# Rank counting of a top-2 expert choice: from GpSimd, behind VectorE's comparisons, to VectorE itself

**Profile.** The page is one execution under the profiler, slowest core; times in us unless marked ns, Lnnn a source line. Parts: engine busy times, 40 slices in busy tenths (PEclk is TensorE's granted clock), DMA queues, the critical chain, the costliest instruction groups (busy, mean ns, idle before and its releaser), DMA issues.

```text
span 1599.7 us, 23763 instructions
## 1 busy us (share of the span) xinstructions
PE 1525.1 (95%) x7633; PEld 642.2 (40%) x7633; DVE 1054.3 (66%) x1385; ACT 1230.7 (77%) x1551; POOL 1316.6 (82%) x1208
## 2 busy tenths in 40 slices
PE   6989969999999999999999999999999999999997
PEld 5985433333333333333333333333333333333433
DVE  7106568777777777777777776667766677777532
ACT  3334627788888888888888888888888888888883
POOL 1006786889999999999999998888988989998766
PEclk9997969999999999999999999999999999999999
DMA  3005420101111111111111121111221111100112
GB/s 135 0 1 127 130 70 9 32 9 30 30 37 30 31 30 37 30 31 30 37 47 47 47 68 52 52 52 31 72 52 37 33 28 30 31 14 14 34 41 60
DMA packets 79686, 68.38 MB, mean 43 GB/s; under 512 B 34832, under 2 KB 74832, under 8 KB 79056
## 3 DMA queue, kind: packets, MB, share of 16 engines
q1 hardware_dynamic: 79568, 66.94, 15.0%
HBM read 50.55 MB, written 16.37 MB: 42 GB/s over the span
## 4 chain that ended last, share of the span: by engine, by line
PE 82%; ACT 10%; DVE 4%; issue 3%; POOL 1%; DMA 0%; ACTq 0%; DVEq 0%; POOLq 0%
PE av L838 28%; PE s_ps L826 19%; PE mx_ps L805 9%; ACT probs L1098 9%; PE s_ps L789 8%; PE s_ps L919 3%; PE s_ps L930 3%; PE s_ps L997 2%; PE s_ps L892 2%; PE s_ps L846 2%; PE s_ps L852 2%; DVE tops L604 1%; PE s_ps L878 1%; PE mx_ps L892 1%; DVE sum_ps L632 1%
## 5 line engine op out<-in xcount | busy, mean ns | idle before, releaser
L604 DVE TENSOR_REDUCE tops<-mx_ps 128x2 f32<-128x1024 f32 x512 | 625.5, 1222 | 344.6 <-PE mx_ps L805 341.4
L566 POOL TENSOR_TENSOR sum_hi<-sum_hi,probs 128x512 f32<-128x512 f32 x448 | 572.1, 1277 | 108.4 <-ACT probs L1098 95.6
L1098 ACT ACTIVATE probs<-s_ps 128x1024 f32<-128x1024 f32 x512 | 497.2, 1022 | 165.5 <-PE s_ps L826 107.4
L1126 ACT ACTIVATE s_ps<-shift_t 128x1024 f32<-128x1024 f32 x510 | 515.2, 1024 | 45.1 <-DVE y L653 21.1
L826 PE MATMUL s_ps<-q_s,k_s 64*128 64x512 f32 x2048 | 490.2, 597 | 1.7 <-ACT s_ps L1126 1.3
L838 PE MATMUL av<-probs,v_sb 128*64 128x512 f32 x2048 | 490.9, 600 | 0.0
L805 PE MATMUL mx_ps<-k_hi,q_hi 64*128 64x512 f32 x1024 | 293.4, 569 | 19.3 <-DVE tops L604 17.1
L632 DVE TENSOR_TENSOR sum_ps<-probs,sum_ps 128x512 f32<-128x512 f32 x416 | 287.3, 691 | 34.8 <-ACT probs L1098 15.2
L826 PEld LDWEIGHTS s_ps<-q_s,k_s 64*128 64x128 f32 x2048 | 180.2, 185 | 156.1 <-ACT s_ps L1126 109.6
L805 PEld LDWEIGHTS mx_ps<-k_hi,q_hi 64*128 64x128 f32 x1024 | 96.0, 184 | 340.3 <-DVE tops L604 229.8
L838 PEld LDWEIGHTS av<-probs,v_sb 128*64 128x64 f32 x2048 | 132.5, 136 | 249.0 <-issue 232.0
(11 more groups left out here) (120 smaller groups left out, 1155.4 us busy)
## 6 DMA issues: line engine op xcount, KB each, us to landing
xv_c<-xv_dram SPq DMA_DIRECT2D x64, 320.0 KB, 3.1
shift_t<-shift_dram SPq DMA_DIRECT2D x29, 512.0 KB, 5.2
xv_dram<-tok_sb SPq DMA_DIRECT2D x32, 160.0 KB, 1.8
x_sb<-x SPq DMA_DIRECT2D x4, 1024.0 KB, 7.4
x_dram<-x_sb SPq DMA_DIRECT2D x8, 512.0 KB, 5.9
x<-x_dram SPq DMA_DIRECT2D x32, 128.0 KB, 2.3
out<-y SPq DMA_DIRECT2D x64, 64.0 KB, 2.1
acc_dram<-acc SPq DMA_DIRECT2D x4, 640.0 KB, 3.5
```

Of the source, the lines that this page charges most:

```text
L566: e.tensor_tensor(a, a0, x, ALU.add).then_inc(hi_added, 1)
L604: v.tensor_reduce(tops[:, u % 2, i, c, :], mx_ps[:], AX.X, ALU.max).then_inc(mx_free, 1)
L1098: a(probs[g % PBUF][:], s_pair[pair_of(g)][:], ACT.Exp, scale=SCALE).then_inc(exp_done, 2)
L1126: a(s_pair[pair_of(g)][:], shift_t[u % 2][:].bitcast(F32), ACT.Copy).then_inc(seed_in, 1)
```

**Starting point.**

- time, median of 3 runs: 1600.45 us (1600.16 to 1601.74)
- the profiled execution: 1601.67 us, span 1599.7 us
- TensorE (PE) busy: 1525.1 us, 95%
- TensorE weight loads (PEld): 642.2 us, 40%
- VectorE (DVE) busy: 1054.3 us, 66%
- ScalarE (ACT) busy: 1230.7 us, 77%
- GpSimd (POOL) busy: 1316.6 us, 82%
- granted TensorE clock, mean of the span: 0.985

**Computes.**

```python
x = L0_attn_x                                   # (2, 2048, 256)
x = x + rnn(layernorm(x), Wi, bi, Wh, bh)       # h = tanh(x Wi' + bi + h Wh' + bh)
y = layernorm(x)
x = x + ffn(y)

def ffn(x):                                     # H, DH, E, SEL = 8, 64, 5, 2
    q, k = heads(x @ Wq), heads(x @ Wk)
    gl_v = (x @ Ws).reshape(b, t, h, e)
    wv = _topk_mask(gl_v, SEL) * sigmoid(gl_v)  # the 2 largest of 5 logits
    xv = einsum('btd,edk->btek', x, Wv)
    v = einsum('bthe,btek->bhtk', wv, xv)
    probs = softmax(q @ k.T * DH ** -0.5)
    attn = einsum('bhij,bhjd->bihd', probs, v)
    mask_o = _topk_mask((x @ Wd).reshape(b, t, h, e), SEL)
    return einsum('bthe,bthk,ekd->btd', mask_o, attn, Wo)
```

**Patch.** VectorE issues both rank updates itself behind each comparison, waiting for the end of each instruction before the next one. GpSimd has the mixing of the values only. The waits of `compare` and `choose` on GpSimd's ranks go away, GpSimd no longer waits for `ranks_set`, and the choices of the groups 0, 1 and 2 stand behind the maxima 1, 5 and 9 instead of 2, 7 and (before maximum) 12.

```diff
--- before.py
+++ after.py
@@ -254,7 +254,7 @@
         back, added, norm2_known, norm2 = sems("back", "added", "norm2_known", "norm2")
         tp2, tp2_out, tok, tok_out, stored = sems("tp2", "tp2_out", "tok", "tok_out", "stored")
         xv_stored = sems(*[f"xv_stored{n}" for n in range(TOKBUF)])
-        ranks_set, compared, rank_link, ranked, gates_ready = sems("ranks_set", "compared", "rank_link", "ranked", "gates_ready")
+        ranks_set, gates_ready = sems("ranks_set", "gates_ready")
         measured, norm2_link = sems("measured", "norm2_link")
 
         w_in, wo_in = sems("w_in0", "w_in1"), sem("wo_in")
@@ -476,19 +476,6 @@
                     ins.then_inc(norm2_link, 1)
                     pool.wait_ge(norm2_link, norm_links[0])
 
-                def count_ranks(n):
-
-                    lo, hi = ROUTED[n]
-                    rk = rank[:, :, lo:hi].rearrange("p c j g e -> p c (j g) e")
-                    for d in range(1, E):
-                        pool.wait_ge(compared, (E - 1) * n + d)
-                        for to, operation in ((rk[:, :, :, 0:E - d], ALU.add), (rk[:, :, :, d:E], ALU.subtract)):
-                            ins = e.tensor_tensor(to, to, above[d][:, :, 0:(hi - lo) * H], operation)
-                            links[0] += 1
-                            ins.then_inc(rank_link, 1)
-                            pool.wait_ge(rank_link, links[0])
-                    e.sem_inc(ranked, 1)
-
                 v_links, o_links = [0], [0]
 
                 def linked(ins, semaphore, count):
@@ -565,7 +552,6 @@
                         a0 = a
                     e.tensor_tensor(a, a0, x, ALU.add).then_inc(hi_added, 1)
 
-                pool.wait_ge(ranks_set, E)
                 for n, (lo, hi) in enumerate(PARTS):
                     pool.wait_ge(measured, hi)
                     statistics(e, norm_link, lo, hi - lo)
@@ -573,11 +559,9 @@
                     e.tensor_scalar(less[:, lo:hi], less[:, lo:hi], -1.0, None, ALU.mult).then_inc(norm2_known, 1)
                 pool.wait_ge(back, L)
                 e.memset(wo_sb[0:DH, 2, :], 0.0).then_inc(consts, 1)
-                for n, ts in enumerate(((0, 1), (2,), (3,), (4, 5), ())):
-                    count_ranks(n)
-                    for t in ts:
-                        for part in range(4):
-                            values(t, part)
+                for t in range(6):
+                    for part in range(4):
+                        values(t, part)
                 for g in range(STEPS + BLOCK):
                     p, s = divmod(g, PAIR)
                     u, j = divmod(g, UNIT)
@@ -704,12 +688,12 @@
 
                     lo, hi = ROUTED[n]
                     eng.wait_ge(tok_out, 3 * B * hi)
-                    if n:
-                        eng.wait_ge(ranked, n)
-                    lg = logit[:, :, lo:hi].rearrange("p c j g e -> p c (j g) e")
+                    lg, rk = [a[:, :, lo:hi].rearrange("p c j g e -> p c (j g) e") for a in (logit, rank)]
                     for d in range(1, E):
-                        v.tensor_tensor(above[d][:, :, 0:(hi - lo) * H], lg[:, :, :, d:E], lg[:, :, :, 0:E - d], ALU.is_gt
-                                        ).then_inc(compared, 1)
+                        more = above[d][:, :, 0:(hi - lo) * H]
+                        link(v.tensor_tensor(more, lg[:, :, :, d:E], lg[:, :, :, 0:E - d], ALU.is_gt))
+                        link(v.tensor_tensor(rk[:, :, :, 0:E - d], rk[:, :, :, 0:E - d], more, ALU.add))
+                        link(v.tensor_tensor(rk[:, :, :, d:E], rk[:, :, :, d:E], more, ALU.subtract))
 
                 def sigmoids(n):
                     w = gates[:, 0:B, slice(*ROUTED[n])].rearrange("p c j g e -> p c (j g e)")
@@ -718,7 +702,6 @@
 
                 def choose(n):
 
-                    eng.wait_ge(ranked, n + 1)
                     top, to = [a[:, :, slice(*ROUTED[n])].rearrange("p c j g e -> p c (j g e)") for a in (rank, gates)]
                     link(v.tensor_scalar(to[:, B:], top[:, B:], SEL - 0.5, None, ALU.is_lt))
                     v.scalar_tensor_tensor(to[:, 0:B], top[:, 0:B], SEL - 0.5, to[:, 0:B], ALU.is_lt, ALU.mult
@@ -740,11 +723,10 @@
                     elif m == 12:
                         compare(3)
                         sigmoids(3)
-                        choose(2)
                     maximum(m)
                     if m in (0, 4, 8):
                         sigmoids(m // 4)
-                    elif m in (2, 7):
+                    elif m in (1, 5, 9):
                         choose(m // 4)
                 compare(4)
                 for g in range(0, STEPS + BLOCK, BLOCK):
```

**Estimate beforehand.** TensorE was taken to set the pace, except where it waits for VectorE to empty the maxima's bank pair. Blocks one and two together +4.9 us, third +0.4, fourth -0.8: +4.5 us, forecast 1604.5 us, range 1599 to 1611.

**Outcome.** Run time went up by 0.97%.

The changed kernel took 1617.13 us (median of 4 runs, 1615.10 to 1617.38), the kernel before 1600.31 us beside it (1600.06 to 1601.74): a ratio of 1.0097, 95% interval 1.0083 to 1.0111. The change made the kernel 16.8 us slower. The forecast was slower by 4 us, with a range that ended at 1611.

A forecast was written before the change was run, and what follows sets the result against it.

The forecast's parts named there:

- the length of a block: VectorE's comparisons for one group: four alone took 1.76 us, so twelve linked instructions would take about 5.3 us.
- the sign of the fourth block: Last block: twelve instructions add about 1 us, but a gate choice moved into slack and contention is gone: -0.8 us.
- the clock: New TensorE idle time could lower its granted clock, already 0.57 to 0.75 at 215 to 245 us: some microseconds more.
- Direction and path: From 156 to 232 us TensorE waits on VectorE's maxima; longer blocks shift everything behind, lastingly; chance of slower 0.58.
- the first block: The maximum behind it ends near 163.2 us, where TensorE wanted the bank at 161.49: +1.7 us.
- The second and the third block: Second, partly beside GpSimd's mixing, ends at 184.9 instead of 180.0 us: total +4.9 us; third adds +0.4 us.

**Why the prediction was wrong.**

The main cause of the slowdown: 40 rank updates moved from GpSimd into blocks of VectorE, one block of twelve instructions for each group of token tiles, for whose end TensorE waits. With the updates alone taken out of the changed kernel it took 1591.9 us instead of 1617.1. (Ranks are then not counted.) GpSimd had time to spare in this stretch: before the change it waited 7.67 us for gates ahead of its third mixing, and while its busy time fell by 29 us, the kernel grew longer. What its updates had cost before is not known by itself; a kernel without updates on either engine was about 8 us below the kernel before.

Three steps of the prediction failed: the length of a block, the sign of the fourth block, and the clock, which it put into the sum with nothing.

- **Direction and path: right.** The prediction said that the blocks stand ahead of the maxima that TensorE waits for and that a shift from this stretch stays to the end. TensorE's idle time before the maxima rose from 19.3 to 30.8 us, and of 17.6 us of shift at 241 us 15.9 us were left at the end.

- **The length of a block: too short.** The prediction took four comparisons, 1.76 us, times three: 5.3 us. A block of twelve with nothing beside it took 6.70 us, and the first block with its maximum cost 3.2 us where 1.7 were forecast. The four comparisons were issued without waits and overlapped; in the changed kernel each instruction waits for the end of the one before. The same four with a wait each took 2.24 us, and the same twelve in an order in which none waits for its direct predecessor took 5.32 us. So the forecast sized the work and left out the waits, 1.4 us a block. The Trainium skill, "VectorE: DVE Perf Modes", section "The DRAIN you can't avoid", reports the same time for eight copies with a semaphore after each and with one after the last only, so that the semaphore costs nothing extra there. These instructions do not follow that: from the start of a 512-element update to the start of the next instruction it took 0.73 us where that one waited for the update and 0.61 us where it did not, and the measurement decides.

- **The fourth block: wrong sign.** The prediction counted -0.8 us for it: about 1 us for twelve instructions instead of four, and 1.8 us back, as one gate choice had moved away and GpSimd's updates would no longer slow it. Measured: +4.5 us up to the next maximum. The 1.8 us came back (from the block's end to VectorE's next maximum 3.77 us before, 2.01 after), but the block grew from 2.96 to 9.25 us. Longer by twelve linked instructions, the block ran into GpSimd's next mixing of values, which starts when its data have landed. The updates of 192 elements then took 1.32 us instead of 0.37. With that mixing held back the block took 5.59 us and the kernel 1612.2 us, 4.9 less, of which the traces place 3.5 in this stretch. So about 2.6 us were the linked instructions' own, where about 1 us was forecast, and 3.7 us the mixing beside them. The prediction counted the slowing by GpSimd that the change removes and not the one that a longer block walks into. The Trainium skill, "SBUF — State Buffer", section "Who interferes with whom", states that a VectorE instruction with two SBUF inputs contends with GpSimd instructions that read SBUF, and that a reduce never does. The trace agrees: the updates stretched, while the reduces of the maxima, which read PSUM, took 1.22 or 1.23 us throughout, also the one at 221.08 us beside a mixing.

- **The clock: named, not counted.** The prediction mentioned a lower clock as a risk of some microseconds and put nothing into the sum. Behind the first new wait the granted clock was 0.50 for 6 us, and four token products took 3.03 us instead of 1.61; between the blocks the changed kernel lost 3.96 us net against the kernel before, 3.9 of it in the same instructions behind the waits. Products without use, put into the waits so that TensorE stayed busy, brought the time from 1617.1 down to 1611.4 us. The kernel before lost clock in this stretch as well, at its own waits, which is why the net is smaller than that. The Trainium skill, "TensorE: Matmul & The Clock Gate", section "What's actually happening", describes a clock that is held at 1.2 GHz by default and released by activity; the trace agrees: 0.50 of the granted clock behind a wait of 3.18 us, and 0.98 again after some 6 us of work.

- **The second and the third block: about right, by luck.** Forecast +3.2 us (from 1.7 to 4.9) and +0.4 us; measured +3.12 and +0.64 up to the next maximum. They were hit with two errors that cancelled: the waits were left out, and the share under GpSimd's mixing was smaller than assumed (three of the twelve instructions of the second block ran beside it, and none of the third's).

- **The range: too narrow.** Its upper end, 1611 us, left 6.5 us above the forecast for the clock and all errors of four blocks at once. What was missed in the first block (1.5 us), in the fourth (5.3) and in the clock (4.0) went the same way and added up. The forecast itself stood 0.5 us lower than its terms: 4.5 us on 1600.45 us make 1605.0, not 1604.5, which changes nothing here.

In sum, of the 17.6 us of shift at 241 us, 11.5 are VectorE's blocks up to the maxima (forecast: 4.5), 4.0 the clock between them (forecast: 0), and 2.1 were there before the change could act: the opening 16 products took 2.02 us in one profiled execution and 3.75 in the other. Of the six kernels tried besides, which differ in nothing there, three had about 2.0 us and three 3.6 to 3.75, so it is not the change. Each kernel has one profiled execution, so whether the value goes with the execution or with the kernel, and why it takes either, stays open.

**What to carry to other kernels.**

Before moving work to a "less busy" engine, ask who waits for that engine in that stretch: here the engine that lost the work had been idle, and the one that got it was waited for by the bottleneck. Price a chain of dependent short instructions from a linked chain in the trace, not from independent ones, and where it can't be avoided, interleave independent instructions so that none waits for its direct predecessor: the same twelve instructions in another order gave about 8 of the 16.8 us back, in part by ending before GpSimd's next mixing. Follow the longer block to its new end and look at what starts there.

**What the runs showed of the hardware that was not expected.**

- A wait for the instruction right before cost VectorE about 0.12 us each: 0.73 against 0.61 us from start to start at 512 elements, and 6.70 against 5.32 us for twelve.
- A 192-element instruction beside GpSimd's 1.3 us instructions took 1.32 us, 3.6 times its 0.37 us alone. The factor was smaller for longer instructions: 512-element updates of the second block took 1.10 instead of 0.69 us (one of 1.65 us in the kernel with the mixing held back).
- Useless products made the kernel 5.7 us faster (4.6 of it in the traced stretch) by keeping the granted clock at full speed behind waits: 1.00 from 140 to 230 us, where the changed kernel had 0.91, 0.95 and 0.77 in the windows up to there. Too many of them (38.4 us for 21.7 us of waits) made it 9.2 us slower.
